# Second self-attention of a decoder: scores and minima one quad of heads ahead of their exponentials

### Which function is being tuned?

```python
def _L1_attn_ref(x, w_qkv, w_out):
    N_HEADS = 16
    NEG = -10000.0
    B, S, E = x.shape
    H = N_HEADS
    D = E // H
    qkv = x @ w_qkv
    q, k, v = jnp.split(qkv, 3, axis=-1)
    q = q.reshape(B, H, S, D)
    k = k.reshape(B, H, S, D)
    v = v.reshape(B, H, S, D)
    qk = jnp.einsum('bhqd,bhkd->bhqk', q, k) / D ** 0.5
    tri = jnp.tril(jnp.ones((S, S), dtype=bool))
    causal = jnp.where(tri, jnp.float32(1.0), jnp.float32(NEG))
    qk = qk + causal
    attn = jax.nn.softmax(qk, axis=-1)
    o = jnp.einsum('bhqk,bhkd->bhqd', attn, v)
    o = o.reshape(B, S, E)
    return o @ w_out
...
x = _layernorm(x + _L1_attn_ref(x, L1_attn_w_qkv, L1_attn_w_out), axis=-1)
```

### What does the change do?

Scores and minima run one quad ahead of the exponentials: in turn k TensorE makes the scores of quad k + 1 and VectorE takes its minima, with the block transposes of the next batch between the second and the third group. ScalarE's order in a turn becomes exponentials 0 and 1, the second pair's copy of the quad before, rows of the next batch, exponentials 2 and 3, the first pair's copy, the sums. The next batch's parts come as queries, keys, values, and then the row transposes of the batch after next; the row transposes of batch 1 stand ahead of the first scores. The divided sums' waits, and the places of the norms and of the sum with the residual rows, change with this.

```diff
@@ -937,44 +937,38 @@
 
             def row_transposes(b):
                 pe.wait_ge(*FFN0("x_ready", 1 if b == 0 else 2))
-                if b:
-                    pe.wait_ge(*G("v_ready", b))
                 for kc in range(CHUNKS):
                     for i in range(2):
                         last = tr(bank[FREE_BANK][:, kc * 256 + i * 128:kc * 256 + (i + 1) * 128],
                                   x_res[:, 2 * b + i, kc * 128:(kc + 1) * 128], ident)
                 last.then_inc(G["xT_psum"], 1)
 
-            def keys(b, k):
+            def queries(b):
                 pe.wait_ge(*G("xT_ready", b + 1))
-                if k >= 2:
-                    pe.wait_ge(*G("o_ready", k - 2))
+                tokens_out(bank[FREE_BANK], g_xT, W1, 0).then_inc(G["q_psum"], 1)
+
+            def keys(b):
                 tokens_out(bank[FREE_BANK], g_xT, W1, DIM).then_inc(G["k_psum"], 1)
 
-            def queries(b, k):
-                pe.wait_ge(*G("k_copied", b + 1))
-                if k >= 2:
-                    pe.wait_ge(*G("o_ready", k - 2))
-                tokens_out(bank[FREE_BANK], g_xT, W1, 0).then_inc(G["q_psum"], 1)
-
-            def values(b, k):
-                pe.wait_ge(*G("q_copied", b + 1))
-                if k >= 2:
-                    pe.wait_ge(*G("o_ready", k - 2))
+            def values(b):
                 tokens_out(bank[FREE_BANK], g_xT, W1, 2 * DIM).then_inc(G["v_psum"], 1)
 
             def values_T(b):
 
                 pe.wait_ge(*G("v_blocks", b + 1))
-                if b == 0:
-                    pe.wait_ge(*G("v_copied", 1))
-                else:
-                    pe.wait_ge(*G("y_ready", b - 1)) if b >= 2 else pe.wait_ge(*G("o_ready", 2))
                 for st in range(2):
                     for e in range(2):
                         last = tr(bank[FREE_BANK][:, (st * 2 + e) * 128:(st * 2 + e + 1) * 128],
                                   g_vb[st][:, e * 128:(e + 1) * 128], ident)
                 last.then_inc(G["vT_psum"], 1)
+
+            def turn_begins(k):
+
+                b, j = k // 4, k % 4
+                if k >= 3:
+                    pe.wait_ge(*G("o_ready", k - 2))
+                if j == 0 and b >= 2:
+                    pe.wait_ge(*G("y_ready", b - 1))
 
             def scores(k):
                 b, st, e = k // 4, k // 2 % 2, k % 2
@@ -1017,17 +1011,12 @@
 
             def outputs_back(k):
 
-                n = k + 2
-                b, j = n // 4, n % 4
+                b, j = (k + 2) // 4, (k + 2) % 4
                 pe.wait_ge(*G("ot_ready", k + 1))
-                if b + 1 < BATCH:
-                    pe.wait_ge(*G(("xT_ready", "k_copied", "q_copied", "v_copied")[j], b + 2))
-                elif j == 0 and n < NQUADS:
-                    pe.wait_ge(*G("v_ready", b + 1))
-                elif k:
-                    pe.wait_ge(*G("o_ready", k))
-                    if n == NQUADS:
-                        pe.wait_ge(*G("y_ready", BATCH - 1))
+                if b + 1 < BATCH and j < 3:
+                    pe.wait_ge(*G(("q_copied", "k_copied", "v_copied")[j], b + 2))
+                elif b + 2 < BATCH and j == 3:
+                    pe.wait_ge(*G("xT_ready", b + 3))
                 for i in range(2):
                     last = tr(bank[FREE_BANK][:, i * 128:(i + 1) * 128], g_oT4[k % 2][:, i * 128:(i + 1) * 128], ident)
                 last.then_inc(G["back_psum"], 1)
@@ -1038,32 +1027,45 @@
                 tokens_out(bank[FREE_BANK], g_oT, w_in["L1_attn_w_out"], 0).then_inc(G["proj_psum"], 1)
 
             row_transposes(0)
-            keys(0, 0)
-            queries(0, 0)
-            values(0, 0)
+            queries(0)
+            pe.wait_ge(*G("q_copied", 1))
+            keys(0)
+            pe.wait_ge(*G("k_copied", 1))
+            values(0)
+            pe.wait_ge(*G("v_copied", 1))
+            row_transposes(1)
+            scores(0)
             for k in range(NQUADS + 2):
                 b, j = k // 4, k % 4
-                if k < NQUADS:
-                    scores(k)
+                if k + 1 < NQUADS:
+                    scores(k + 1)
                 if 1 <= k <= NQUADS:
                     probabilities_T(k - 1, 1)
-                if j == 0 and b < BATCH:
+                if k == 0:
+                    pe.wait_ge(*G("xT_ready", 2))
+                turn_begins(k)
+                if b < BATCH and j == 0:
                     values_T(b)
-                if b + 1 < BATCH:
-                    if j == 0:
-                        row_transposes(b + 1)
-                    if j == 1:
-                        keys(b + 1, k)
-                    if j == 2:
-                        queries(b + 1, k)
-                    if j == 3:
-                        values(b + 1, k)
+                if b + 1 < BATCH and j == 0:
+                    pe.wait_ge(*G("v_ready", b + 1))
+                    queries(b + 1)
+                if b + 1 < BATCH and j == 1:
+                    pe.wait_ge(*G("q_copied", b + 2))
+                    keys(b + 1)
+                if b + 1 < BATCH and j == 2:
+                    pe.wait_ge(*G("k_copied", b + 2))
+                    values(b + 1)
+                if b + 2 < BATCH and j == 3:
+                    pe.wait_ge(*G("v_copied", b + 2))
+                    row_transposes(b + 2)
                 if 1 <= k <= NQUADS:
                     outputs(k - 1)
-                if k >= 2:
-                    outputs_back(k - 2)
                 if k < NQUADS:
                     probabilities_T(k, 0)
+                if k >= 2:
+                    if k == NQUADS - 4:
+                        pe.wait_ge(*G("v_ready", BATCH))
+                    outputs_back(k - 2)
                 if j == 3 and 1 <= b < BATCH:
                     project(b - 1, k - 1)
             pe.wait_ge(w_loaded[3], LOADS[3])
@@ -1405,30 +1407,29 @@
                 A(g_oT4[k % 2], bank[SUM_BANK][:, 0:SEQ], ACT.Copy).then_inc(G["ot_ready"], 1)
 
             xT_out(0)
-            for n in range(3):
+            for n in (1, 0, 2):
                 rows_out(0, n)
+            xT_out(1)
+            act.wait_ge(*G("zeroed", 1))
             for k in range(NQUADS + 1):
                 b, j = k // 4, k % 4
+                if k < NQUADS:
+                    exponential(k, 0)
+                    exponential(k, 1)
                 if k >= 1:
                     tall_out(k - 1, 1)
                 if j == 0 and b < BATCH:
-                    act.wait_ge(*G("zeroed", 1))
                     values_out(b)
+                if b + 1 < BATCH and j < 3:
+                    rows_out(b + 1, (1, 0, 2)[j])
+                if b + 2 < BATCH and j == 3:
+                    xT_out(b + 2)
                 if k < NQUADS:
-                    exponential(k, 0)
-                if b + 1 < BATCH:
-                    if j == 0:
-                        xT_out(b + 1)
-                    else:
-                        rows_out(b + 1, j - 1)
-                if k < NQUADS:
-                    exponential(k, 1)
+                    exponential(k, 2)
+                    exponential(k, 3)
+                    tall_out(k, 0)
                 if k >= 1:
                     sums_out(k - 1)
-                if k < NQUADS:
-                    exponential(k, 2)
-                    tall_out(k, 0)
-                    exponential(k, 3)
 
 
             act.wait_ge(*G("x_ready", 1))
@@ -1897,21 +1898,20 @@
                 for v in g_v:
                     last = V.memset(v[:, :, :, HEAD_DIM], 1.0)
                 last.then_inc(G["zeroed"], 1)
+                query_blocks(0)
                 key_blocks(0)
-                query_blocks(0)
                 value_blocks(0)
 
             combine(S, MOE0, step, 1, self1_in)
 
-            def maxima(k):
+            def maxima(k, g):
                 dve.wait_ge(*G("s_psum", k + 1))
-                for g in range(4):
-                    if k >= 2 and g % 2 == 0:
-                        dve.wait_ge(*G("pT_psum", 2 * k - 3 + g // 2))
-                    for i in range(2):
-                        last = V.tensor_tensor_reduce(g_probs[k % 2][g][:, i * SEQ:(i + 1) * SEQ], bank[WIDE_BANK + g][:, i * SEQ:(i + 1) * SEQ],
-                                                      g_mask[:, i, :], 1.0, 3e38, ALU.add, ALU.min, g_max[:, k % 2, g, i:i + 1])
-                    last.then_inc(G["max_ready"], 1)
+                if k >= 2 and g % 2 == 0:
+                    dve.wait_ge(*G("pT_psum", 2 * k - 3 + g // 2))
+                for i in range(2):
+                    last = V.tensor_tensor_reduce(g_probs[k % 2][g][:, i * SEQ:(i + 1) * SEQ], bank[WIDE_BANK + g][:, i * SEQ:(i + 1) * SEQ],
+                                                  g_mask[:, i, :], 1.0, 3e38, ALU.add, ALU.min, g_max[:, k % 2, g, i:i + 1])
+                last.then_inc(G["max_ready"], 1)
 
             def normalise_quad(k):
                 dve.wait_ge(*G("back_psum", k + 1))
@@ -1948,29 +1948,28 @@
 
```

(31 more changed lines are left out.)

### What does the profiler show before the change?

One profiled execution on the slowest core, in us unless ns is written; L12 is line 12 of the kernel. 1 busy time (PEld: TensorE's weight loads), 2 busy tenths in 40 slices (PEclk: granted clock), 3 DMA queues, 4 the chain that ended last, 5 costly groups with the idle time before them and its releaser, 6 DMA issues.

```text
span 1148.1 us, 17664 instructions
## 1 busy us (share of the span) xinstructions
PE 848.5 (74%) x5091; PEld 569.3 (50%) x5093; DVE 584.2 (51%) x1868; ACT 426.0 (37%) x1022; POOL 112.6 (10%) x120
## 2 busy tenths in 40 slices
PE   3899997676759499993268886498876733999960
PEld 2556654444548477772245554344443421666640
DVE  2233354445372266664865776866577640322228
ACT  2133433442221244441058874386495611111100
POOL 0000000110017100003600000000000014000013
PEclk9599999987589799997669999676698856999985
DMA  9920002700003656553300000540000002111012
GB/s 309 352 93 1 1 1 102 338 0 1 0 15 107 200 183 183 184 184 109 100 1 1 1 1 1 232 208 0 0 0 0 2 14 91 42 46 46 32 44 90
DMA packets 65396, 95.14 MB, mean 83 GB/s; under 512 B 7616, under 2 KB 59200, under 8 KB 63808
## 3 DMA queue, kind: packets, MB, share of 16 engines
q1 hardware_dynamic: 60736, 81.89, 20.8%
q0 software_dynamic: 4608, 12.59, 3.4%
HBM read 55.66 MB, written 38.80 MB: 82 GB/s over the span
## 4 chain that ended last, share of the span: by engine, by line
PE 57%; DVE 17%; ACT 9%; issue 9%; POOL 5%; DMA 3%; SPq 0%; DVEq 0%; ACTq 0%; POOLq 0%
PE psum L790 11%; PE psum L806 8%; PE psum L496 4%; POOL sorted_x L2148 4%; ACT expert_in L1389 3%; PE psum L1001 3%; PE psum L585 3%; PE psum L557 3%; PE psum L916 3%; PE psum L780 3%; PE psum L488 3%; PE psum L797 2%; PE psum L928 2%; DVE y_acc L1818 1%; PE psum L480 1%
## 5 line engine op out<-in xcount | busy, mean ns | idle before, releaser
L790 PE MATMUL psum<-expert_in,work 128*128 x576 | 149.4, 389 | 1.4 <-issue 1.1
L806 PE MATMUL psum<-expert_out,work 128*128 x384 | 105.9, 388 | 0.9 <-DVE work L1798 0.7
L790 PEld LDWEIGHTS psum<-expert_in,work 128*128 128x128 f32 x576 | 86.9, 195 | 38.6 <-issue 37.8
L1293 ACT ACTIVATE work<-psum 128x256 f32<-128x256 f32 x120 | 46.2, 385 | 150.1 <-PE psum L780 150.0
L780 PE MATMUL psum<-const,work 128*128 128x128 f32 x240 | 48.2, 285 | 48.0 <-DMA work<-sorted_x 37.0
L1600 DVE TENSOR_REDUCE expert_in<-psum 128x2 f32<-128x256 f32 x64 | 32.8, 554 | 89.1 <-PE psum L560 89.0
L2159 POOL DMA_INDIRECT work<-sorted_y,pos x48 | 46.1, 960 | 315.9 <-DMA sorted_y<-work 301.9
L1783 DVE TENSOR_TENSOR work<-work,psum 128x512 f32<-128x512 f32 x24 | 16.5, 688 | 113.9 <-ACT work L1300 113.9
L1464 ACT ACTIVATE work<-psum,work 128x256 f32<-128x256 f32 x128 | 71.0, 562 | 8.2 <-DVE work L1989 7.5
L1300 ACT ACTIVATE work<-psum 128x64 f32<-128x64 f32 (+1 forms) x120 | 35.9, 299 | 88.2 <-PE psum L790 83.8
L806 PEld LDWEIGHTS psum<-expert_out,work 128*128 128x128 f32 x384 | 63.7, 191 | 7.5 <-issue 2.0
(11 more groups left out here) (244 smaller groups left out, 1603.3 us busy)
## 6 DMA issues: line engine op xcount, KB each, us to landing
expert_in<-in_expert_in SPq DMA_DIRECT2D x8, 2048.0 KB, 14.6
sorted_x<-zeros SPq DMA_DIRECT2D x15, 1024.0 KB, 10.7
work<-sorted_x SPq DMA_DIRECT2D x120, 128.0 KB, 2.1
sorted_y<-work SPq DMA_DIRECT2D x120, 128.0 KB, 1.8
expert_out<-in_expert_out SPq DMA_DIRECT2D x4, 2048.0 KB, 28.4
x_res<-in_x SPq DMA_DIRECT2D x1, 1024.0 KB, 7.5
w_region<-in_L_attn_w_attn SPq DMA_DIRECT2D x1, 768.0 KB, 7.9
sorted_x<-x_res,pos POOLq DMA_INDIRECT x48, 2.4
```

Source lines behind the costliest of these rows:

```text
L790: last = mm(dst, xgT[a][:, kc, :], w, start=kc == 0, stop=kc == 1)
L806: last = mm(bank[moe.y_banks[a]][:, 0:DIM], hidT[a][:, n * 128:(n + 1) * 128], w_d[:, bass.ds(e_d, 1), n, :], start=n == 0, stop=n == n_k - 1)
L1293: A(xgT[u % 2].rearrange("p c n -> p (c n)"), bank[u % 2][:, 0:DIM], ACT.Copy)\
```

### What were the times without the change?

| what | value |
|---|---|
| median of 3 runs (lowest to highest) | 1160.87 us (1159.39 to 1168.75) |
| profiled execution: time, span | 1150.0 us, 1148.1 us |
| the stage: first row transposes to the last quad divided | about 569 to 713 us of the span |
| busy in 620 to 640 us: TensorE, VectorE, ScalarE | 17.29, 14.63, 16.11 us of 20; granted clock 1.00 |
| busy in 680 to 700 us (last batch): the same | 13.79, 15.20, 16.11 us of 20; granted clock 1.00 |
| a turn in the last batch, in the chain of waits | 693.56 - 686.77 = 6.79 us |

### What happened to the run time?

Slower: a run takes 1.3% more time than it did.

| what | before | after |
|---|---|---|
| median of 13 runs each, on the same chips | 1153.59 us | 1165.97 us |
| lowest to highest | 1140.89 to 1172.41 us | 1154.07 to 1179.12 us |
| ratio after to before, 95% interval | | 1.0134 [1.0096, 1.0172] |
| profiled execution: time, span | 1150.0, 1148.1 us | 1166.92, 1165.1 us |

The kernel became 1.3% slower. The ratio compares undisturbed runs alone, since some executions of any kernel here are a little slower, which is why it isn't the ratio of the medians. The two spans differ by 17.0 us, and all of it lies in the stage that was changed. To see where, the stage is cut at six points.

What follows compares the result with a forecast made beforehand. The prediction took a new loop of 7.4 us to hold the turns with a projection, leaving gain only in the last batch; -4.4 + 2.5 + 1.5 + 2 = +1.6 us gave 1162 us, 8 in 10 between 1149 and 1170.

Steps and rivals of the forecast that it cites:

- the start: Second self-attention's beginning: scores(0) behind batch 1's row transposes, so first minima start some 2.5 us later.
- new loop through three engines: Second self-attention, turns with a projection: rows' copy round to the next rows' copy, 7.4 us, holds turns at 7.3 to 7.4.
- the last batch: Batch that projects nothing: four turns of 6.79 us fall to about 5.7, -4.4 us.
- the sum: Second self-attention's terms added: -4.4 + 2.5 + 1.5 + 2 = +1.6 us, giving 1162 us.
- The removed wait: ScalarE's 1.18 us wait for the transposes of the exponentials, each turn, goes: 19 us at most over 16 turns.
- The turns around the row transposes: Project, then values, then queries in line cost about 1 us in each of two batches, +2 in all.
- The norms on VectorE's tail: Norms of batch 2, spread over later turns, put about 1.5 us on VectorE's tail.
- The forecast's strongest way to the other side: Rows' copy early enough that the loop doesn't bind: ScalarE's 6.1 us sets the turn, about 1146 us; faster by over 1%: 0.17.

Runs made afterwards that it cites:

- both orders put back: Changed kernel with scores(0), values' transposes and their copy ahead of batch 1's row transposes, and block transposes behind the fourth group of minima: 1148.68 us, ratio 0.9979.

### Why was the prediction right in direction and wrong in size?

The main cause of the loss is the new order of work in the start, together with a new loop through three engines, which also keeps the steady turns from paying for it: from the last tokens' rows to the copy of quad 4 the stage took 48.73 us instead of 36.81, which is 11.9 of the 17.0 us by which it grew, and with both orders put back it took 37.05. The other large part, 4.3 us in the last batch, came with a fall of TensorE's granted clock.

The measured time, 1165.97 us, lies in the forecast range of 1149 to 1170, and the forecast of slightly slower had the sign right. But 1162 was +1.6 us against a median before of 1160.87, "within 1%" was the likeliest case (0.74, against 0.09 for what came), and the change came out 1.34% slower [0.96, 1.72]. That the time is only 4 us from 1162 is luck: over 13 runs the kernel before has a median of 1153.59 us, 7.3 us below the three runs that the sum started from, and this hides most of the error in the change. Two terms of the sum failed, the start by 9.4 us and the last batch by 8.7.

- **The removed wait, right in what it is worth.** The forecast said that ScalarE's wait of 1.18 us per turn goes, but that a new loop through three engines holds the turn: rows' copy, block transposes, two groups of minima, the next scores, transposes, projection, and the next rows' copy, 7.4 us in all. The turn measured 7.28 us (before 7.30), and the chain runs through exactly these. With the block transposes moved behind the last minima, and nothing else, the turn fell to 6.12 us, about ScalarE's own work. That the loop sets the turn held, and it was shown by that run. The wait did not wholly go: 0.59 us stayed ahead of the second pair's copy, and 0.70 us came ahead of the rows' copy.
- **The start, mis-sized: 2.5 us forecast, 11.9 measured.** The forecast counted only that the scores of quad 0 now stand behind row transposes that wait for the last tokens. That term was right in size: the first minima began 3.0 us later, and with these scores put back ahead, 3.4 us came back. Two more were missed. The values' transposes and copy also stand in line behind them, ahead of the queries; putting these back too made it 5.7 us. And the loop, which in steady turns only replaces an old wait, is longer in the first turns, where TensorE's granted clock is not yet steady (0.63 over 583 to 607 us): there the rows' copies are 8.9 and 9.0 us apart, not 7.28, and all of the difference is in TensorE's parts. Taking the block transposes out of the loop gave 6.0 us at the start. With both orders put back, the stretch from the last tokens' rows to quad 4 took 37.05 us, where it had been 36.81 before the change and 48.73 with it, and the kernel took 1148.68 us, ratio 0.9979 [0.9938, 1.0020] to the kernel before.
- **A part of the start is the clock.** With spare transposes that kept TensorE busy until the last tokens came, and the order left as changed, 3.1 us of the start's loss went, with the clock low again from about 589 us. So the new order makes the start's loss (putting it back gave 11.7 of 11.9 us), and a part of what it costs, 3.1 us in this profile, goes through the clock: with the new order TensorE waited 2.97 us for minima in the start, and the clock was low behind that wait. How large that part is in all stays open.
- **The last batch, wrong in sign: -4.4 us forecast, +4.3 measured.** The forecast took turns of 5.7 us without asking for the clock. In the changed kernel the granted clock there was 0.75 and the stretch took 27.72 us (before: 23.38 at 1.00). With spare transposes in TensorE's wait the clock stayed at 1.00 and it took 21.78 us in both kernels that had them, with turns of 5.98. So a gain is there, 1.6 us, and the clock cost 5.9 in this profile. Even at the full clock the gain is not 4.4: three turns give 0.8 each, and the last one, up to its second pair's copy, is 0.85 longer than before (3.85 instead of 3.00). In the profiles of four other kernels, which differ from the changed one only ahead of this batch, the fall was shorter and it took 23.68 us in three and 25.29 in the fourth: this term changes from run to run. The Trainium skill, "TensorE: Matmul & The Clock Gate", section "What's actually happening", has two states of the clock, 1.2 and 2.4 GHz. The trace agrees: 16 score matmuls took 2.09 us at a granted clock of 0.50 and 1.15 us at 1.00.
- **The turns around the row transposes.** About +1 us was forecast for each of two batches, from three pieces of TensorE's work now standing in line. The first came out at +0.96; the second at -0.26, where no batch follows whose queries would wait (that this is why was not tried). The sum was +0.7, not +2.
- **The norms on VectorE's tail, forecast at 1.5 us, cost 0.07.** From the last pair's copy to the cross-attention it takes 12.06 us, and took 11.99. In both kernels VectorE works there on the norm of batch 2: its steps on the `rs_` tiles ran from 707.65 to 711.53 us before, and from 727.25 to 731.90 us after. So no norm was added to the tail.

The sum by the parts is 11.9 + 1.0 - 0.3 + 4.3 + 0.1 = 17.0 us. The forecast's strongest way to the other side, that the loop doesn't bind and the turn falls to 6.1, takes an order that the change doesn't have. With the block transposes moved out of the loop the turn was 6.12, and the kernel was still not faster than before (ratio 1.0029 [0.9993, 1.0064]), as the start kept a loss of 5.9 us.

### What carries over to other kernels?

When work is moved one stage ahead, follow one item through the lists of all engines until it comes back to the same instruction, and add up the loop: an operation put between two others for want of a better place can hold the turn as long as the wait that was taken away. Then walk the first two turns, at the durations of the low clock, and look in each list for what stands behind a wait for late data but needs none of it. Here a loop that cost nothing in the steady turns cost 6.0 us there.

### What did the runs show that was not expected?

- The table load of the exponential (1.28 us) was hidden in a wait in the kernel before, and in the changed one it stands behind the wait for the first minima. ScalarE in the timeline of the kernel after:

```profile
587.37 1.28 ACT L1391 ACT_TABLE_LOAD   x1 [2.31 <-DVE expert_in L1912]
588.66 1.71 ACT L1391 ACTIVATE expert_in<-expert_in 128x256 f32<-128x256 f32 x4
```

  In the kernel before, the load started at 578.42 us, 5.9 us ahead of the first exponential. The Trainium skill, "ScalarE: Activation LUTs", section "What ACT_TABLE_LOAD costs", gives about 1283 ns for it, and the trace agrees; the drain of about 1380 ns that it adds doesn't show in these rows, where the exponential began 1.29 us after the load did. The chain of waits of the start doesn't pass through the load; what its new place alone costs was not tried.
- The clock fell in the last batch though TensorE had worked more than before a little ahead of it: 6.34 of 8 us over 692 to 700 us in the kernel after, 5.85 in the kernel before, both at 1.00. What differs right ahead of the fall is the length of a wait. In the kernel after, TensorE waited 1.66 us for a pair's copy up to 703.36 us, and the 16 products with the values that followed took 1.94 us; those of the quad before, at 697.29 us, took 1.07. In the four other kernels with this last batch and no spare work, too, the first slow matmuls came right behind such a wait, of 1.66 to 1.71 us. In the kernel before no wait of TensorE in this batch was longer than 1.21 us, and the clock stayed at 1.00. Not every wait of 1.66 us was followed by a fall (the one up to 697.29 was not), so why the clock fell when it did stays open.
